# Reciprocal deviations of five layer norms moved from ScalarE and VectorE to GpSimd, with tables called early and GpSimd's constants reordered

### What does this kernel compute?

```python
x = x + attention(_ln_c(x))          # keys and values from a 2x2 downsampling, itself normalized
t = to_tokens(x)
t = t + moe_silu(_ln_t(t))           # 16 experts, top 2, silu(x @ w0) * (x @ w1) @ wo
x = from_tokens(t)
x = x + conv(_ln_c(x))               # depthwise 3x3, batch norm, relu, prune, 1x1, batch norm, relu, prune
t = to_tokens(x)
t = t + moe_gelu(_ln_t(t))           # 8 experts, top 2, gelu(x @ W1 + b1) @ W2 + b2

def _ln_t(v, eps=1e-05):             # _ln_c: the same over channels, eps=1e-06
    m = jnp.mean(v, axis=-1, keepdims=True)
    s = jnp.var(v, axis=-1, keepdims=True)
    return (v - m) / jnp.sqrt(s + eps)
```

### Which lines change?

The square roots and the reciprocals of the norms go. GpSimd adds epsilon to the variance and raises the sum to the power -1/2, and VectorE normalizes with that. The same is done for the two batch norms' deviations. ScalarE runs three one-element activations (Exp, Silu, Gelu) ahead of the stages that use these functions. On GpSimd, the small constants come before the first norm's power, and the batch-norm deviations, the scaled query bias, the `xres` addition, the padded image's clearing and the diagonal matrices after it; `xres` also waits until VectorE has finished the first norm.

```diff
@@ block.gpsimd
-            nc.gpsimd.memset(eps_t[:, 0:1], EPS_C).then_inc(consts, 1)
-            nc.gpsimd.memset(eps_t[:, 1:2], EPS).then_inc(consts, 1)
+            lns = [(NT, EPS_C), (2, EPS), (NT, EPS), (NT, EPS_C), (NT, EPS)]
+
+            def rstd_of(n):
+                t, eps = lns[n]
+                pool.wait_ge(var_done, n + 1)
+                step(nc.gpsimd.tensor_scalar(rstd[:, 0:t], mv[:, 0:t, 1], eps, None, ALU.add))
+                settle()
+                nc.gpsimd.tensor_tensor(rstd[:, 0:t], rstd[:, 0:t], neg_half[:, 0:t], ALU.pow).then_inc(rstd_done, 1)
+
+            nc.gpsimd.memset(neg_half[:], -0.5).then_inc(consts, 1)
+            pool.wait_ge(consts, 1)
...
-            pool.wait_ge(cols_in, 16)
-            nc.gpsimd.tensor_scalar(qb4[:], c_("q_b"), float(HD) ** -0.5, None, ALU.mult).then_inc(consts, 1)
-
-            pool.wait_ge(x_in, 16)
-            pool.wait_ge(rows_in, 16)
-            nc.gpsimd.tensor_tensor(xres[:], xin[:], row_b[:, 1, :].unsqueeze(1).broadcast_to([P, NT, C]), ALU.add).then_inc(xres_done, 1)
-
             step(nc.gpsimd.memset(ones[:], 1.0))
...
                 step(nc.gpsimd.memset(mine[m][:], 0.0))
+            rstd_of(0)
+            pool.wait_ge(cols_in, 16)
+            step(nc.gpsimd.tensor_scalar(bn_r[:], c_("bn_v"), EPS, None, ALU.add))
+            settle()
+            nc.gpsimd.tensor_tensor(bn_r[:], bn_r[:], neg_half[:, 0:2], ALU.pow).then_inc(bnv_rstd, 1)
+            nc.gpsimd.tensor_scalar(qb4[:], c_("q_b"), float(HD) ** -0.5, None, ALU.mult).then_inc(consts, 1)
+
+            pool.wait_ge(xn_done, NT)
+            pool.wait_ge(x_in, 16)
+            pool.wait_ge(rows_in, 16)
+            nc.gpsimd.tensor_tensor(xres[:], xin[:], row_b[:, 1, :].unsqueeze(1).broadcast_to([P, NT, C]), ALU.add).then_inc(xres_done, 1)
+
             step(nc.gpsimd.memset(xpad[:], 0.0))
...
+            rstd_of(1)
             nc.gpsimd.memset(ysort[:], 0.0).then_inc(acc_zero, 1)
 
             for m in range(2):
+                rstd_of(2 + 2 * m)
                 pool.wait_ge(tokens_out[m], 16)
...
                     nc.gpsimd.memset(ysort[:], 0.0).then_inc(acc_zero, 1)
+                    rstd_of(3)
@@ block.scalar (every call of ln_std goes as well)
-            act.wait_ge(consts, 3)
-            act.wait_ge(cols_in, 16)
-            nc.scalar.activation(bn_s[:], c_("bn_v"), ACT.Sqrt, bias=eps_t[:, 1:2]).then_inc(bnv_std, 1)
-            ln_std(0)
+            act.wait_ge(consts, 1)
+            nc.scalar.activation(warm[:, 0:1], neg_half[:, 0:1], ACT.Exp)
...
             route(0)
+            nc.scalar.activation(warm[:, 1:2], neg_half[:, 0:1], ACT.Silu)
...
             route(1)
+            nc.scalar.activation(warm[:, 2:3], neg_half[:, 0:1], ACT.Gelu)
@@ block.vector
-                dve.wait_ge(std_done, nth_ln + 1)
-                link(nc.vector.reciprocal(rstd[:, 0:tiles], std[:, 0:tiles]))
+                dve.wait_ge(rstd_done, nth_ln + 1)
...
-            dve.wait_ge(bnv_std, 1)
-            link(nc.vector.reciprocal(bn_t[:], bn_s[:]))
+            dve.wait_ge(bnv_rstd, 1)
             a = COLS["dw_b"][0]
-            link(nc.vector.tensor_tensor(bn_scale[:], bn_t[:], c_("bn_g"), ALU.mult))
+            link(nc.vector.tensor_tensor(bn_scale[:], bn_r[:], c_("bn_g"), ALU.mult))
```

More of the change, by code:

```diff
@@ L81, in program @@
         masked_kb = sb("masked_kb", [P, HEADS])
-        eps_t = sb("eps_t", [P, 2])
+        neg_half = sb("neg_half", [P, NT])
+        warm = sb("warm", [P, 3])
         diag = sb("diag", [P, len(PE_TAPS), C])
@@ L95, in program @@
         mv = sb("mv", [P, NT, 2])
-        std = sb("std", [P, NT])
         rstd = sb("rstd", [P, NT])
@@ L159, in program @@
         gateT = sb("gateT", [E1, NTOK])
-        bn_s = sb("bn_s", [P, 2])
+        bn_r = sb("bn_r", [P, 2])
         bn_t = sb("bn_t", [P, 2])
@@ L183, in program @@
         dve_step = sem("dve_step")
-        var_done, std_done = sem("var_done"), sem("std_done")
-        bnv_std = sem("bnv_std")
+        var_done, rstd_done = sem("var_done"), sem("rstd_done")
+        bnv_rstd = sem("bnv_rstd")
         bn_done = sem("bn_done")
@@ L352, in _ @@
                     nc.gpsimd.memset(ysort[:], 0.0).then_inc(acc_zero, 1)
+                    rstd_of(3)
         @block.scalar
         def _(act):
[L357 to L362, removed]
-            act.wait_ge(consts, 3)
-            act.wait_ge(cols_in, 16)
-            nc.scalar.activation(bn_s[:], c_("bn_v"), ACT.Sqrt, bias=eps_t[:, 1:2]).then_inc(bnv_std, 1)
-            ln_std(0)
+            act.wait_ge(consts, 1)
+            nc.scalar.activation(warm[:, 0:1], neg_half[:, 0:1], ACT.Exp)
             act.wait_ge(xn_tr, 1)
             nc.scalar.copy(xnT[:, 0:512], bank[0][:]).then_inc(xnT_lo, 1)
-            ln_std(1)
+            act.wait_ge(consts, 2)
             for hf in range(2):
@@ L400, in route @@
             def route(m):
-                ln_std(2 + 2 * m)
                 act.wait_ge(rows_tr, 2 * m + 1)
@@ L418, in _ @@
             steps(0, experts0)
-            ln_std(3)
             act.wait_ge(tables_made, 1)
```

### What does the profiler show before the change?

One profiled execution on the slowest core, in us unless ns is written; L12 is line 12 of the kernel. 1 busy time (PEld: TensorE's weight loads), 2 busy tenths in 40 slices (PEclk: granted clock), 3 DMA queues, 4 the chain that ended last, 5 costly groups with the idle time before them and its releaser, 6 DMA issues.

```text
span 245.7 us, 4083 instructions
## 1 busy us (share of the span) xinstructions
PE 172.5 (70%) x1140; PEld 143.5 (58%) x1140; DVE 130.9 (53%) x498; ACT 77.2 (31%) x202; POOL 75.7 (31%) x102
## 2 busy tenths in 40 slices
PE   0158769968147999999820699572597999999800
PEld 0134347757023899999820287361356999998700
DVE  1863778854892344545424898957913232221216
ACT  0201644553002444332220034130014566565400
POOL 3690000000007771057662000000177702554610
PEclk9999999995557999999985599855567999999975
DMA  5970000002006877668115000020075654551144
GB/s 201 385 307 0 0 1 0 3 1 85 0 4 189 292 225 221 187 211 237 61 53 171 0 4 0 0 85 0 0 230 174 189 154 147 174 177 33 38 139 138
DMA packets 15844, 27.76 MB, mean 113 GB/s; under 512 B 2376, under 2 KB 7120, under 8 KB 15312
## 3 DMA queue, kind: packets, MB, share of 16 engines
q1 hardware_dynamic: 13776, 23.32, 29.3%
q0 software_dynamic: 2048, 4.20, 5.8%
HBM read 23.83 MB, written 3.67 MB: 112 GB/s over the span
## 4 chain that ended last, share of the span: by engine, by line
PE 59%; DVE 21%; DMA 8%; issue 5%; ACT 3%; POOL 2%; DVEq 0%; SPq 0%; POOLq 0%; ACTq 0%
PE bank L885 20%; PE bank L893 13%; PE bank L815 3%; PE bank L915 3%; PE bank L853 3%; PE bank L833 2%; PE bank L773 2%; DMA ysel<-answers 2%; DVE work L609 2%; DMA col<-cols 2%; DVE xn L488 2%; DVE stats L477 2%; DMA xblk<-tokens,slot_tok 2%; DVE ysel L678 2%; DMA answers<-ysort,slot_pair 2%
## 5 line engine op out<-in xcount | busy, mean ns | idle before, releaser
L343 POOL DMA_INDIRECT xblk<-tokens,slot_tok x32 | 30.6, 955 | 109.3 <-DVE slot_tok L616 100.1
L885 PE MATMUL bank<-xT,wcur 128*128 x432 | 59.3, 282 | 2.5 <-issue 2.1
L885 PEld LDWEIGHTS bank<-xT,wcur 128*128 128x128 f32 x432 | 54.1, 197 | 3.5 <-issue 3.4
L348 POOL DMA_INDIRECT answers<-ysort,slot_pair x32 | 31.1, 971 | 41.7 <-DVE ysort L646 40.2
L455 ACT ACTIVATE hidT<-bank,b_sb 128x128 f32<-128x128 f32 x92 | 26.2, 370 | 16.4 <-PE bank L893 16.3
L666 DVE TENSOR_TENSOR hidT<-act_in,bank 128x256 f32<-128x256 f32 x31 | 13.1, 421 | 28.2 <-PE bank L893 21.8
L646 DVE SCALAR_TENSOR_TENSOR ysort<-bank,mine,ysort 128x128 f32 x54 | 18.8, 348 | 16.3 <-PE bank L893 16.1
L893 PE MATMUL bank<-w_sb,hidT 128*128 x184 | 24.2, 276 | 0.5 <-ACT hidT L455 0.5
L893 PEld LDWEIGHTS bank<-w_sb,hidT 128*128 128x128 f32 x184 | 22.3, 192 | 0.7 <-issue 0.7
L417 ACT ACTIVATE act_in<-bank 128x256 f32<-128x256 f32 x31 | 11.9, 384 | 25.3 <-PE bank L885 25.3
L773 PE MATMUL bank<-ident,xn 128*128 128x128 f32 x24 | 6.8, 455 | 18.6 <-DVE xn L488 18.6
(11 more groups left out here) (176 smaller groups left out, 274.1 us busy)
## 6 DMA issues: line engine op xcount, KB each, us to landing
wcur<-w SPq DMA_DIRECT2D x54, 256.0 KB, 3.2
wo_sb<-wo SPq DMA_DIRECT2D x2, 1024.0 KB, 9.7
w_sb<-w SPq DMA_DIRECT2D x2, 1024.0 KB
ysel<-answers SPq DMA_DIRECT2D x8, 256.0 KB, 3.5
tokens<-xn SPq DMA_DIRECT2D x2, 512.0 KB, 2.9
col<-cols SPq DMA_DIRECT2D x1, 600.0 KB, 5.1
xin<-x_tok SPq DMA_DIRECT2D x1, 512.0 KB, 4.1
xblk<-tokens,slot_tok POOLq DMA_INDIRECT x32, 3.5
```

Of the source, the lines that this page charges most:

```text
L343: pool.indirect_dma_start(xblk[:, j, :], None, tokens[m], bass.IndirectOffsetOnAxis(ap=slot_tok[:, j:j + 1], axis=0)).then_inc(blk_in[m][j ...
L348: pool.indirect_dma_start(answers[m], bass.IndirectOffsetOnAxis(ap=slot_pair[:, j:j + 1], axis=0), ysort[:, j, :], None).then_inc(y_out[m] ...
L885: ins = mm(bank[2 + b % 2][:, c * P:(c + 1) * P], wcur[:, b % WSLOTS, c * P:(c + 1) * P], xT[:, bass.ds(at, 1), :], start=True, stop=True)
```

### How fast was the old version?

| | us |
|---|---|
| median of three runs | 248.8 |
| the three runs | 247.15, 248.8, 250.07 |
| the profiled execution | 247.44 |
| its span | 245.7 |
| busy: PE | 172.5 (70%) |
| busy: VectorE (DVE) | 130.9 (53%) |
| busy: ScalarE (ACT) | 77.2 (31%) |
| busy: GpSimd (POOL) | 75.7 (31%) |

### What happened to the run time?

The edit cost 1.6% of the run time.

The changed kernel is slower: 252.54 us median (250.82 to 255.78, 4 runs) against 248.18 us (247.15 to 250.07, 4 runs) for the kernel before on the same chip, a ratio of 1.0165 with a 95% interval of 1.0093 to 1.0238. Its profiled execution took 250.82 us with a span of 248.7 us, 3.0 us above the span before; so the two traces show 3.0 us of the 4.1 us that the ratio stands for (0.0165 x 248.18).

The account below looks back on a forecast made before the run. The path at the change was taken as a serial one-core chain of norm, transposes, downsampling matmuls and keys; 4.2 + 0.8 + 0.2 - 0.8 = 4.4 us gained, so 248.8 becomes 244.4 us, range 242.3 to 246.9 us.

Parts of the forecast that it names:

- the addition and the power together: GpSimd's epsilon addition and power in the first norm, with their waits: priced at about 0.8 us from its smallest arithmetic, 0.23 us.
- about 0.2 us lost in each: Other four norms: GpSimd's pair replaces square root and reciprocal (about 0.6 us), losing about 0.2 us each, 0.8 in all.
- the strongest way to a slower kernel: GpSimd's power takes 1.6 us, not about 0.4: five norms lose 6 us more, about 250.4 us; chance within 1%: 0.14.
- The gain at the start: First norm: constants moved into GpSimd's idle wait, `xres` addition behind the norm; end near 10.9, not 15.19 us: 4.2 gained.
- VectorE's copy beside the moved addition: Behind the first norm: copies that meet the `xres` addition read PSUM and should not be held; no loss counted.
- The early Gelu table: Before the first hidden block of the Gelu experts: removes a 1.28 us load, third up-projection starts earlier, 0.8 us gained.
- Silu: Early Silu table: brings nothing, as gathers arriving until 81.76 us hold the start of that stage.
- The 0.2 us for the batch norm's reciprocal: Before the first scores: one small reciprocal goes, 0.2 us gained.

### Why was the prediction wrong?

**The main cause: the power on GpSimd takes 1.68 us for a norm of eight columns.** The forecast put the addition and the power together, with their waits, at about 0.8 us, by GpSimd's smallest arithmetic. In norms 2, 3 and 4 (before the first experts, the convolution and the second experts) they took 2.14 us from the variances to the first normalization, where square root and reciprocal had taken 0.61 us. This lies on the path of every norm: until the power is done VectorE can't normalize, and the products behind the norm wait with it. With the power undone in norms 2, 3 and 4 alone, the kernel took 245.98 us instead of 252.54 us, a ratio to the kernel before of 0.9899 instead of 1.0165; with norm 1 (on the downsampled image) undone too, 243.31 us, a ratio of 0.9841 (0.972 to 0.9963). But for Exp's table, in whose place the square root's was called early, the rest of the change stayed in that run, so the power in norms 1 to 4 turns a gain of about 1.6% into a loss of about 1.6%.

**The step that failed is the price of an operation for which no row existed.** It was taken from a one-column multiplication (0.23 us), and "about 0.2 us lost in each" of the four norms behind the first followed; the three late ones lost 1.53 us each. The power's two sizes in the trace after, 0.72 us for two columns and 1.68 us for eight, show that it isn't ruled by a fixed cost: 0.16 us a column comes on top of 0.40 us. The forecast did name this as the strongest way to a slower kernel, with 1.6 us for a power and 250.4 us as the time. That is what happened, and the measured time lies beyond even that. As 250.4 us is within 1% of 248.8 us, the forecast's 14% for such a time covered it; a time more than 1% slower, as measured, had been given 4%, with nothing in the rows to call it unlikely.

**What even that rival lacked is the clock behind a longer wait.** It counted waits alone. In the changed kernel's convolution TensorE ran at a granted clock of 0.50 from 142 to 146 us, where it had 1.00, and the stretch took 20.81 us against 19.70 us. TensorE was at the lower level before this norm in either kernel; behind the longer wait the clock rose later. With the late powers undone the stretch was 19.70 us again. In all eight traces it took 19.70 to 20.22 us with square root and reciprocal ahead of the convolution and 20.62 to 21.47 us with the power, so not all of the 1.11 us need be the power's. Behind norm 1, where the power is only 0.72 us long, the keys and the attention took 35.24 us instead of 32.48 us, and 0.59 us of this is norm 1's own longer wait; with norm 1 alone undone they took 32.11 us, and the kernel 249.09 us, by the ratios about 2.8 us less than with the power. When norm 1's wait was lengthened to 1.12 us with idle square roots and no power, that stretch took 35.44 us in the profiled execution and half clock came back between 30 and 36 us; at 0.84 us of wait it took 32.51 us. So the longer wait is enough for the lower clock to come, though not in every execution; whether its length decides, or the moment at which the next products fall, no run separates. The page "TensorE: Matmul & The Clock Gate" of the Trainium skill (Part 1: The HAM clock gate) says that the clock follows how busy TensorE has been lately; the lower clock behind the longer waits agrees.

**The gain at the start came, at its forecast size by luck.** Forecast were 4.2 us, with the normalizations of the first norm from 8.05 to 10.9 us instead of up to 15.19 us. They ran from 9.03 to 11.20 us, 1.0 us late because of the power, and then undisturbed, at 2.17 us instead of 6.73 us: 3.99 us won. Of these 0.37 us are the input's, which came earlier in the execution traced after (4.57 us against 4.94 us). The contention that the reordering removed is in the trace before: one normalization, of 0.34 us in the median, took 2.81 us beside GpSimd's addition for `xres` (shortest, median and longest in ns):

```profile
L488 DVE TENSOR_SCALAR xn<-xin,mv,rstd x16: 328/342/2807, 8.5 to 142.2; 128x128 f32<-128x128 f32 x16
```

The Trainium skill's "GPSIMD Engine Reference" (section 8, Key points) says that GpSimd shares its SBUF interfaces with VectorE, for VectorE's two-port modes and its instructions with two SBUF inputs. The trace agrees on the contention; which of the two cases it is, no row shows. But the 6.73 us is one execution's: with the same order of GpSimd another trace had 4.39 us and norm 1's variances at 19.81 us, only 1.55 us later than the changed kernel's 18.26 us. So the 3.99 us are not a gain of every run. With the power in norm 0 and the batch norms alone the kernel was 3.9 us faster by its ratio ((1 - 0.9841) x 248); with about 0.9 us of this in the Gelu experts, some 3 us are left by estimate for the start, within a wide interval. VectorE's copy beside the moved addition took 0.69 us as before, as the forecast had it.

**The early Gelu table was read rightly.** Calling it ahead was forecast to bring 0.8 us, by an earlier third product with the experts' first weights: this product follows the second by 0.21 us instead of 0.95 us, 0.74 us won. The whole stretch from norm 4 to the end is 0.94 us shorter, at 84.02 us; it took 83.32 to 84.38 us in the six traces with the early table and 84.64 and 84.96 us in the two without. No run took the early table out by itself. For Silu nothing was forecast; the stretch with its experts is 0.25 us shorter, which is less than the traces differ there (83.96 to 85.30 us). The 0.2 us for the batch norm's reciprocal can't be told apart within the stretch that the clock lengthened.

What stays open is how often an execution meets the half clock: the runs of one kernel differ by a few microseconds, and only one execution of each was traced.

### What carries over to other kernels?

Before an operation is moved to another engine, find its time there in a trace, at its shape; if there is none, carry its price as an open range and let the chances follow, as a power of eight columns costs as much here as an addition of some 700 columns (1.68 / 0.0023). GpSimd was idle in the late norms and still the wrong place: an idle engine helps only if its time, from the releasing event to the waiting one, is shorter than that of the engines relieved. And a wait ahead of TensorE must be priced twice, once as itself and once as the clock that the products behind it may lose.

### What did the runs show of the hardware that was not expected?

- GpSimd's power to -1/2 took 1.66 to 1.68 us on 128 x 8 and 0.72 to 0.73 us on 128 x 2 in the traces that have it; only the batch norms' two columns took 0.81 us in two of them.
- The granted clock in the windows is not a full account early in a run. In the run that lengthened norm 1's wait with six idle square roots the windows say 1.00 from 15 to 30 us, as in the run with the power in norm 0 and the batch norms alone; yet the same pair of products of 512 columns, ahead of norm 1's wait, took 1.92 us in the former and 1.02 us in the latter:

```profile
17.60 1.92 PE L818 MATMUL bank<-xnT,col 128*128 128x512 f32 x2
```

```profile
17.38 1.02 PE L815 MATMUL bank<-xnT,col 128*128 128x512 f32 x2
```

  The durations of like products are the surer sign there: 1.92 against 1.02 us points to the lower level in the one and the higher in the other, under the same recorded 1.00.
- One-element activations run nearly back to back: three square roots took 0.39 us together, where one early activation alone (Exp) is recorded with 0.20 us.
- ScalarE's table load takes 1.28 us in each case, and the activation behind it starts 0.01 us after its end (187.68 + 1.28 = 188.96 us, Gelu at 188.97 us). The Trainium skill's "ScalarE: Activation LUTs" (What ACT_TABLE_LOAD costs) gives the load as about 1283 ns, which agrees, and a drain of about 1380 ns with it, which no row here shows behind the load.
